# A loop over the samples that turns inside the tile stage instead of behind it

### Which function is being tuned?

```python
x = x + _L0_conv_ref(_gn(x), ...)   # whitening by 8 channel groups: covariance, power iteration, one 128x128 product
x = x + _L1_conv_ref(_gn(x), ...)   # deformable convolution: depthwise 3x3, layer norm, GELU, offsets and
                                    # mask (softmax over 9 taps, 16 groups), bilinear sampling, projection
x = x + _L2_conv_ref(_gn(x), ...)   # attention in 64 windows of 7x7 pixels and a token, 16 heads, then
                                    # attention between the windows and a projection
x = x + _L3_conv_ref(_gn(x), ...)   # mask around the channel's centre of mass, ReLU, 3x3 convolution
```

### Which lines change?

The loop of each of the three engines is turned: its body now begins inside the tile stage of one sample and ends at the same place in the next sample. TensorE and ScalarE cut behind slot 9 of 0 to 34 (the second tile), VectorE behind slot 14 (the third tile). What came before the cut for sample 1, and what comes behind it for sample 15, stands ahead of the loop and behind it; the loop has 14 passes instead of 15. The work of `sample_tiles` is unchanged and in the same order within each engine; it is called by ranges of slots. `rebase` sets the sample from which an engine's own count of steps goes on. Beside this, TensorE issues the group mean behind the first whitening product, and not behind the second.

```diff
+PE_TURN, ACT_TURN, DVE_TURN = 10, 10, 15
...
+    def rebase(self, i):
+        self.base = i * self.per
...
                 if n is not None:
-                    whiten(n, (0, 1))
+                    whiten(n, (0,))
                 group_mean(i, 1, 7)
                 if n is not None:
-                    whiten(n, (2, 3, 4))
+                    whiten(n, (1, 2, 3, 4))
...
-            sample_tiles(0, None)
+            first_tiles(0, None)
             last_tiles(0, None)
             far_sample(0)
-            with pe.Fori(0, N - 1) as i:
-                windows(i, i + 1)
-                sample_tiles(i + 1, i)
+            windows(0, 1)
+            first_tiles(1, 0)
+            with pe.Fori(0, N - 2) as i:
                 last_tiles(i + 1, i)
                 far_sample(i + 1)
+                windows(i + 1, i + 2)
+                first_tiles(i + 2, i + 1)
+            last_tiles(N - 1, N - 2)
+            far_sample(N - 1)
             windows(N - 1, None)
             rest(N - 1)
...
-            with act.Fori(0, N - 1) as i:
-                windows(i, i + 1)
-                sample_tiles(i + 1, i)
-                last_tiles(i + 1)
+            windows(0, 1)
+            first_tiles(1, 0)
+            with act.Fori(0, N - 2) as i:
+                own.rebase(i + 1)
+                last_tiles(i + 1, i)
                 far_sample(i + 1)
+                windows(i + 1, i + 2)
+                first_tiles(i + 2, i + 1)
...
-            with dve.Fori(0, N - 1) as i:
-                windows(i, i + 1)
-                sample_tiles(i + 1, i)
+            windows(0, 1)
+            slots(1, 0, range(0, DVE_TURN))
+            with dve.Fori(0, N - 2) as i:
+                ownm.rebase(i + 1)
+                owne.rebase(i)
+                slots(i + 1, i, range(DVE_TURN, TR * SHIFTS))
                 far_sample(i + 1)
+                windows(i + 1, i + 2)
+                slots(i + 2, i + 1, range(0, DVE_TURN))
```

More of the change, by code:

```diff
@@ L1002, in project_windows, with first_tiles @@
                 mm.then_inc(y2_p.sem, 1)
-            def sample_tiles(n, i):
+            def first_tiles(n, i):
                 pe.wait_ge(o_s.sem, o_s.at(n, 0))
                 project(n, 1, 0)
[L1007 to L1028, removed]
@@ new lines, in first_tiles, with slots @@
+                slots(n, i, range(0, PE_TURN))
+            def slots(n, i, which):
+                for s in which:
+                    c, dy = s // SHIFTS, s % SHIFTS
+                    if dy == 0 and c + 1 < TR:
+                        project(n, c + 1, 1)
+                    if s < TR * SHIFTS - 1:
+                        sum_taps(n, c, dy)
+                    if i is not None and 2 * s != CONV_Q[-1]:
+                        after_windows(i, 2 * s)
+                    if dy == 0 and c:
+                        turn_sum(n, c - 1)
+                    elif dy == 1:
+                        if c + 1 == TR:
+                            pe.wait_ge(nf_d.sem, nf_d.at(n))
+                            nc.tensor.transpose(ps[0:1, 7, 0:PT], near[0:PT, NEAR:NEAR + 1], ident[0:PT, 0:PT]
+                                                ).then_inc(nf_p.sem, 1)
+                        if c:
+                            project_out(n, c - 1)
+                    elif dy == 4 and c + 2 < TR:
+                        project(n, c + 2, 0)
+                    if i is not None and 2 * s + 1 != CONV_Q[-1]:
+                        after_windows(i, 2 * s + 1)
@@ L1030, in last_tiles @@
             def last_tiles(n, i):
+                slots(n, i, range(PE_TURN, TR * SHIFTS))
                 k = CHUNKS - 1
@@ L1340, in aggregated, with first_tiles, slots, last_tiles @@
                                      ).then_inc(ag_s.sem, 1)
-            def sample_tiles(n, i):
+            def first_tiles(n, i):
                 copy_offsets(n, 1, 0)
-                for c in range(TR):
+                slots(n, i, range(0, ACT_TURN))
+            def slots(n, i, which):
+                for s in which:
+                    c, dy = s // SHIFTS, s % SHIFTS
                     ahead = c + 1 < TR
[L1346 to L1367, removed]
+                    if c and dy == 0:
+                        taps_sum(n, c - 1)
+                    elif c and dy == 1:
+                        turned_sum(n, c - 1)
+                    elif c and dy == 2:
+                        sampled(n, c - 1)
+                    if ahead and dy == 0:
+                        copy_offsets(n, c + 1, 1)
+                    elif ahead and dy == 2:
+                        exp_mask(n, c + 1)
+                    if i is not None:
+                        after_windows(i, 2 * s)
+                    if ahead and 0 < dy < 3:
+                        hats(n, c + 1, dy - 1)
+                    elif c + 2 < TR and dy == 4:
+                        copy_offsets(n, c + 2, 0)
+                    if i is not None:
+                        after_windows(i, 2 * s + 1)
+            def last_tiles(n, i):
+                slots(n, i, range(ACT_TURN, TR * SHIFTS))
                 taps_sum(n, TR - 1)
@@ L1393, in _ @@
                 before_last(s, 0)
-            sample_tiles(0, None)
-            last_tiles(0)
+            first_tiles(0, None)
+            last_tiles(0, None)
             far_sample(0)
-            with act.Fori(0, N - 1) as i:
-                windows(i, i + 1)
-                sample_tiles(i + 1, i)
-                last_tiles(i + 1)
-                far_sample(i + 1)
+            windows(0, 1)
[3 more added lines that the diff above has]
+                last_tiles(i + 1, i)
+                far_sample(i + 1)
+                windows(i + 1, i + 2)
+                first_tiles(i + 2, i + 1)
+            own.rebase(N - 1)
+            last_tiles(N - 1, N - 2)
+            far_sample(N - 1)
             own.end()
@@ new lines, in slots @@
+                    if s == 0:
+                        dve.wait_ge(cp_img.sem, cp_img.at(n))
+                        alone(dve)
+                    multiply(n, c, dy)
+                    if dy == 0:
+                        by_row(n, c, 1 if c else 2)
+                    elif c and dy == 1:
+                        by_row(n, c, 2)
+                    if ahead and dy == 3:
+                        sum_mask(n, c + 1)
+                        norm_mask(n, c + 1)
+                    if i is not None:
+                        after_windows(i, 2 * s)
@@ new lines, in slots @@
+                    if ahead and dy == 1:
+                        shift_mask(n, c + 1)
+                    if c and dy == 3:
+                        sampled_stats(ownm, n, c - 1)
+                    if not ahead and dy == 0:
+                        V.tensor_reduce(near[0:PT, NEAR:NEAR + 1], near[0:PT, 0:NEAR], AX.X, ALU.add).then_inc(nf_d.sem, 1)
+                    if not ahead and dy == 4:
+                        dve.wait_ge(nf_p.sem, nf_p.at(n))
+                        far_flag(n)
+                    if i is not None:
+                        after_windows(i, 2 * s + 1)
@@ L2013, in rest @@
+                    if ahead and dy == 4:
+                        rows_by_mask(n, c + 1)
+                        by_row(n, c + 1, 0)
             def rest(i):
@@ L2026, in _ @@
                 before_last(s, 0)
-            sample_tiles(0, None)
+            slots(0, None, range(0, TR * SHIFTS))
             far_sample(0)
-            with dve.Fori(0, N - 1) as i:
-                windows(i, i + 1)
-                sample_tiles(i + 1, i)
-                far_sample(i + 1)
+            windows(0, 1)
[4 more added lines that the diff above has]
+                slots(i + 1, i, range(DVE_TURN, TR * SHIFTS))
+                far_sample(i + 1)
+                windows(i + 1, i + 2)
+                slots(i + 2, i + 1, range(0, DVE_TURN))
+            ownm.rebase(N - 1)
+            owne.rebase(N - 2)
+            slots(N - 1, N - 2, range(DVE_TURN, TR * SHIFTS))
+            far_sample(N - 1)
             windows(N - 1, None)
```

### Where does the old version spend its time?

The page is one execution under the profiler, slowest core; times in us unless marked ns, Lnnn a source line. Parts: engine busy times, 40 slices in busy tenths (PEclk is TensorE's granted clock), DMA queues, the critical chain, the costliest instruction groups (busy, mean ns, idle before and its releaser), DMA issues.

```text
span 9445.1 us, 289882 instructions
## 1 busy us (share of the span) xinstructions
PE 7953.1 (84%) x123582; PEld 4488.4 (48%) x123582; DVE 7424.2 (79%) x9217; ACT 4160.5 (44%) x7020; POOL 191.3 (2%) x253
## 2 busy tenths in 40 slices
PE   6457898888988888898889889888988988898897
PEld 6324445454444545444454544445454444545454
DVE  2478787978888797888889788888979888897973
ACT  0034535444453544445354544545454444535432
POOL 0000000000000000000000000000000000000000
PEclk7579899999999999899999989999998999999998
DMA  5000111111011111102111110201111120111101
GB/s 120 0 20 17 50 37 43 42 44 49 25 53 33 52 33 45 47 26 56 31 51 33 46 46 27 59 28 50 33 48 44 31 59 25 48 33 48 45 26 56
DMA packets 231852, 391.63 MB, mean 41 GB/s; under 512 B 26736, under 2 KB 168016, under 8 KB 223312
## 3 DMA queue, kind: packets, MB, share of 16 engines
q1 hardware_dynamic: 230544, 372.67, 14.1%
HBM read 190.38 MB, written 130.55 MB: 34 GB/s over the span
## 4 chain that ended last, share of the span: by engine, by line
PE 49%; DVE 30%; issue 14%; ACT 5%; DVEq 1%; DMA 0%; SPq 0%; POOL 0%; ACTq 0%; POOLq 0%
PE ps L765 7%; PE ps L900 7%; DVE arena L1731 6%; PE ps L699 4%; DVE arena L1708 4%; DVE arena L1714 4%; PE ps L1001 4%; PE ps L798 4%; PE ps L991 3%; PE ps L814 3%; PE ps L773 3%; DVE arena L1786 3%; PE ps L787 2%; PE ps L721 2%; DVE arena L1826 2%
## 5 line engine op out<-in xcount | busy, mean ns | idle before, releaser
L900 PE MATMUL ps<-arena,ident 64*64 64x512 f32 x5600 | 1665.9, 646 | 346.3 <-DVE arena L1731 341.7
L902 PE MATMUL ps<-arena,ident 48*64 48x512 f32 x5600 | 1670.8, 647 | 0.0
L1731 DVE TENSOR_TENSOR arena<-arena 112x2560 f32<-112x2560 f32 x560 | 1578.3, 2819 | 7.4 <-PE ps L902 1.4
L900 PEld LDWEIGHTS ps<-arena,ident 64*64 64x64 f32 x5600 | 470.7, 141 | 1314.7 <-issue 1305.7
L765 PE MATMUL ps<-arena,wqk 128*128 128x400 f32 x2048 | 893.8, 554 | 147.5 <-DVE arena L1835 105.8
L699 PE MATMUL ps<-vp,convw 128*128 128x448 f32 x2016 | 832.9, 551 | 19.2 <-ACT vp L1327 19.2
L1714 DVE TENSOR_TENSOR arena<-arena 112x576 f32<-112x576 f32 x1008 | 764.1, 758 | 34.9
L814 PE MATMUL ps<-arena 64*64 64x33 f32 x32768 | 642.2, 226 | 140.3 <-issue 84.1
L1820 DVE COPY arena<-ps 128x400 f32<-128x400 f32 x512 | 293.2, 573 | 539.9 <-PE ps L765 539.6
L1243 ACT ACTIVATE arena<-ps 112x864 f32<-112x864 f32 x224 | 199.2, 889 | 1137.2 <-PE ps L721 1132.4
L1826 DVE TENSOR_REDUCE arena<-ps 128x16 f32<-128x800 f32 x512 | 505.4, 987 | 242.3 <-PE ps L787 238.3
(11 more groups left out here) (300 smaller groups left out, 12693.2 us busy)
## 6 DMA issues: line engine op xcount, KB each, us to landing
windows_out<-arena SPq DMA_DIRECT2D x1024, 100.0 KB
arena<-windows_out SPq DMA_DIRECT2D x224, 256.0 KB, 4.0
arena<-windows_out SPq DMA_DIRECT2D x224, 192.0 KB, 3.3
arena<-in_wqk SPq DMA_DIRECT2D x16, 2048.0 KB, 8.1
arena<-in_x_t SPq DMA_DIRECT2D x16, 1568.0 KB, 10.4
arena<-in_x SPq DMA_DIRECT2D x16, 1568.0 KB, 7.3
arena<-arena SPq DMA_DIRECT2D x32, 784.0 KB
out_x<-xb SPq DMA_DIRECT2D x112, 224.0 KB, 2.0
```

The source lines that it names most:

```text
L900: nc.tensor.matmul(ps[half, 3, :], ident[0:SLOT, 0:SLOT], prod[0:SLOT, ring(c, dy), dx, :], start=(s < 2), stop=(s >= TAPS - 2), skip_grou ...
L902: mm = nc.tensor.matmul(ps[half, 4, :], ident[SLOT:PT, SLOT:], prod[SLOT:PT, ring(c, dy), dx, :], start=(s < 2), stop=(s >= TAPS - 2), ski ...
L1731: V.tensor_tensor(prod[0:PT, ring(c, dy), :, :].rearrange("p k (n e) -> p k n e", e=CG), taps.to_broadcast([PT, SHIFTS, N64, CG]), for_tap ...
```

### What were the times without the change?

| | before |
|---|---|
| median of 3 runs | 9431.34 us (9422.09 to 9446.05) |
| the profiled execution: its time, its span | 9447.01 us, 9445.1 us |
| TensorE matmul busy | 7953.1 us (84%) |
| VectorE busy | 7424.2 us (79%) |
| ScalarE busy | 4160.5 us (44%) |
| chain that ended last | PE 49%, DVE 30%, issue 14%, ACT 5% |
| mean granted TensorE clock | 0.923 of full speed |

### Faster or slower?

The edit hardly moved the run time (-0.41%).

| | before | after |
|---|---|---|
| median | 9438.39 us (11 runs, 9422.09 to 9475.21) | 9409.98 us (11 runs, 9377.73 to 9428.15) |
| ratio to before, 95% interval | 1 | 0.9959 (0.9946 to 0.9972) |
| the profiled execution: its span | 9445.1 us | 9426.3 us |
| mean granted TensorE clock | 0.923 | 0.926 |

A forecast was written before the change was run, and what follows sets the result against it. At the end of a pass all three engines jump at the same place with nothing else left to run. 14 seams at 3.8 us (5.2 back, 1.4 lost) give 53 us: 9431 becomes 9378 us, range 9335 to 9425.

The forecast's parts named there:

- The seam: Between two samples' tile stage and query products: the jump costs 6.38 us of the chain; 5.2 us expected back each time.
- the branch around the far block: At the end of a pass: VectorE stands 1.84 us, hidden in the first pass; about 1.2 us stays in view later.
- The jumps at the new places: In the tile stage, 13 times: waits hide most; loss 1.4 us, 1.1 on VectorE and 0.3 on TensorE.
- The group mean: Among the whitening products, one product forward: counted as nothing, since the query products follow the same whitening products either way.
- The sum: Whole kernel: 14 seams at 3.8 us are 53 us, so 9431 becomes 9378 us.
- The way to the slower side: Tile stage: both jumps show whole (5.7 us), TensorE's clock lags 2 us more; 9465 us; slower by over 0.3%: 0.08.

### Why was the prediction right, and where it was off?

**The outcome.** Forecast were 9378 us and a gain of 53 us; measured were 9410 us and a ratio of 0.9959, a gain of 28 us by the medians and 39 us by the ratio. In the medians the kernel is faster because the jump back to the start of the loop is gone from the seam between two samples, where nothing could hide it: the seam, from the last copy of one sample's tile stage to the first query copy behind it, went from 11.80 to 5.77 us (median) in 14 places. It is faster by so little because the same edit moved TensorE's instructions in memory, and TensorE now runs out of them once in most samples in the middle of the attention stage: 5.77 us per pass lost between window pairs 16 and 24 (of 0 to 31; the attention takes two windows at a time) in the profiled execution.

**The seam: right in its mechanism, too small in size.** The prediction took the loop's first pass, which has no jump before it, as the measure of a seam without one, held back 1.2 us for the branch around the far block, and arrived at 5.2 us. It was 6.01 us. The branch costs TensorE nothing there: it starts 0.05 us behind the copy that it needs. The prediction also read the jump off VectorE's stand of 4.67 us alone. In the kernel before TensorE's first whitening product does start behind VectorE's instruction, but TensorE has a jump of its own, and that one is enough: with TensorE's loop alone put back, and VectorE ready 0.2 us before the copy even begins, the seam was back at 11.4 us. VectorE's alone was not tried; by the kernel before, where its instruction ends 3.6 us behind the copy (median), the estimate is that it would hold the seam nearly as long. Of the 6.0 us, 3.9 are TensorE's later start (3.95 us behind the copy and now 0.05, medians). The other 2.0 are its clock: the five whitening products and the group mean took 7.0 us behind the stand and take 5.0 us now, and in the pass shown the granted clock went from 0.60 to 1.00. The prediction had both in one number, 6.38 us, without knowing that a third of it was clock.

**The jumps at the new places: small, as forecast.** Forecast was a loss of 1.4 us, 1.1 on VectorE and 0.3 on TensorE, because later waits take up the rest. VectorE stands 2.7 us, 13 times. Between slot 14 and the seam the turned kernel lost 1.46 us, and where TensorE turns 0.02 us. That the first number is so near is luck: in four other kernels with VectorE's loop turned at the same place the stretch from slot 14 was 0.0 to 0.8 us longer than in the kernel before.

**The group mean: nothing in the time, but not free.** Issuing it one product earlier was counted as nothing; alone on the kernel before it gave 0.9995 (0.9986 to 1.0005). Where no jump covers it, it costs 0.34 us: TensorE then waits 0.49 us for VectorE's sums, and the first seam took 5.77 us with this edit alone and 5.43 us without. The 6.38 us that the prediction read off, less these 0.34 us, are the 6.0 us measured. Every seam of the turned kernel has this wait, some 5 us in all as an estimate (14 times 0.34). The turned kernel with the mean in its old place was not tried.

**The sum: the step that failed.** "14 seams at 3.8 us" (5.2 us saved less 1.4 us lost) took for granted that what is saved at the seam stays saved, and that a pass has no other cost of where its code lies. At 6.0 - 1.5 us per pass the sum would have been 63 us. A term of about -5.8 us per pass, at a place that the diff doesn't touch, was missing.

TensorE's instructions come by DMA in pieces of 16 KB, 256 instructions each. Once per sample two transfers of 784 KB run, the tile rows, and move data until some 8 us after their start. With these cut short the piece in question started 2.98 us (median) after they began, 1.9 to 2.9 us before TensorE came to its edge; with them whole it started 4.7 to 8.5 us after they began in the passes with a stand. In the kernel before a piece was fetched 2.24 us (median) before the rows began, and the next was due late enough that TensorE didn't stand for it. The turned kernel has one more copy of the attention and the first slots ahead of its loop, which shifts the edges of the pieces by about half a piece: the last fetch before the rows is now 3.73 us ahead of them, and TensorE is out of instructions while the next is held up, 2.08 us in the mean and 4.22 us in the pass shown. Then its clock is at 1.2 GHz for a part of the products that follow (granted clock 0.84 over the two pairs, and 1.00 before).

Three runs show that this is the cause. With the transfers cut to one column of eight the turned kernel took 9365.2 us (0.9908), while the same cut gave the kernel before nothing (1.0005). With the transfers whole and 32 idle products in the set-up, which move TensorE's code by 128 instructions, half a piece, the stand and the slow clock went from the loop's passes, and the time was 9344.6 us (0.9883). That is 0.76% below the turned kernel, and more than the gain forecast. Not all of those 0.76% need be this one stand: moving the edges moves them everywhere, and of 7.9 us per pass 5.6 lie between pairs 16 and 24.

That the time still came out within the range is in part luck. In the two profiled executions a pass went from 547.46 to 547.20 us: the missing term took back nearly all of what the seam and another 1.5 us between pairs 0 and 16 gave. Of the 18.8 us between these two spans 13.6 lie in the first pass, which the prediction did not count. The profiled execution of the turned kernel was 18 us above its median, so the term may be smaller in the others.

The Trainium skill has the pieces, "Runtime: NRT & Kernel Launch", section "Instruction fetch mechanics": a FIFO refilled in blocks of 16 KiB (256 instructions) by a DMA queue of the sequencer's own, and a taken branch to a target outside its window waits for a fetch. By the rows here both hold: transfers of 16384 bytes with stands 256 instructions apart, and 4.1 us (median) from TensorE's loop branch to its next instruction, with a 16 KB transfer that starts about 1.5 us behind the branch. The same section calls the cost of crossing a block's edge "mostly hidden". In the kernel before it shows a little: inside groups of the 64 short products TensorE stood 0.7 to 1.3 us (mean) at three places of every pass. With a large transfer in its way it was up to 4.22 us.

**The way to the slower side** that the prediction named was that both jumps would show whole in the tile stage, for 9465 us. They didn't, and TensorE's clock did fall for a while, but in another stage and for another reason.

What stays open: why the first pass of the profiled execution, which no jump precedes in either kernel, gained 13.6 us while the 13 after it gained 0.26 us each. Of the 13.6 us 8.0 lie between pairs 16 and 24, where the granted clock was 0.89 before and 1.00 after. With the group mean alone moved on the kernel before this stretch of the first pass took 62.3 us and not 67.9, so much of it may be that one execution. Moving the start of the row transfers instead of the code wasn't tried.

### What carries over to other kernels?

A loop's jump is best put where each engine has work queued or waits anyway; look for the place where the engines' waits are, and look at each engine's jump: one that is left at the seam can hold it nearly as long as all of them. Any edit that changes the number of instructions ahead of a long loop also moves where TensorE's code is cut into pieces, so compare the stretches that the edit did not touch: a stand of several microseconds in the middle of a group of products that wait for nothing can be code that has not arrived; look for a gap in the 16 KB transfers of the instruction queue. If a large transfer starts a few microseconds before it, move the transfer or pad the code by a part of a piece, and measure.

### What did the runs show of the hardware that was not expected?

- A 16 KB piece of TensorE's code that would have come about 3 us after the row transfers began (median 2.98 us with thin rows) comes 5.0 us after with full ones, and 7.2 us in the kernel that turns two slots earlier (medians). The code's transfers are held up by data under way.
- The edges of the pieces lie by address, one every 256 instructions. With the loop cut two slots earlier the stand stayed at the same product; with 128 instructions more in the set-up the edges moved by 128.
- With thin rows the piece for that place started only 1.9 to 2.9 us before TensorE came to its edge.
- From the branch that ends a pass to the next instruction it took TensorE 4.1, VectorE 4.0 and ScalarE 2.8 us (medians of the kernel before, three engines at once); VectorE took 3.15 us at its new place.
- 128 instructions that do nothing, once, took 0.76% off the time of a kernel of 289,652 instructions, as they moved the code behind them.
